# Four of 21 pixel columns of a patch sum multiplied as high and low fp32r parts, with GpSimd computing the low parts

## The chip, the core and the metric

One NeuronCore of a Trainium2 chip runs the whole program. Its engines are TensorE (PE; its weight loads are listed apart as PEld), VectorE (DVE), ScalarE (ACT), GpSimd (POOL) and SyncE (SP, which only issues DMAs here). The metric is the device time of one execution in microseconds (us), lower is better.

## The reference, cut to what matters

A vision transformer block on 128 images of 3 x 224 x 224. Each image is cut into 8 x 8 patches of 28 x 28 pixels; a patch is a vector of 2352 numbers, multiplied by a 128-column weight. Then comes attention over a sliding window, then a mixture of 16 experts (two per token) with a shared expert, then a feed-forward.

```python
patches = X.reshape(B, C, N_PATCHES, PATCH, N_PATCHES, PATCH)
patches = patches.transpose(0, 2, 4, 1, 3, 5).reshape(B, N_PATCHES * N_PATCHES, IN_D)
tokens = jnp.einsum('bpi,hi->bph', patches, W) + b      # <- the patch sum
tokens = tokens * pos_embed                             # with a class token in front
h = h + attention(layernorm(h))                         # window of 64, sigmoid output
h = h + experts_and_ff(layernorm(h))
```

## The kernel before

Three stages run one after the other. Stage 1, from about 20 to 490 us, makes the tokens, the attention and the routing; stage 2, to about 800 us, runs the experts; stage 3 adds up and runs the feed-forward. The change lies in stage 1 alone.

**Stage 1** goes through 16 groups of 512 tokens (8 images). A group's pixels are loaded by SP in two halves of four images. In SBUF 84 partitions hold channel and pixel row; three DVE copies per half (`move_block`, L940) bring the last 7 pixel columns of each row to the idle partitions, so that 21 pixel columns with 128 rows remain. The patch sum of a half is then 21 matmuls of 128 x 128 weights on 256 tokens, all into one bank, in six units: five "quads" of four pixel columns and one of a single column (`xlast`). ACT copies each unit into a dense buffer first (`copy_units`, L629: 1024 columns a quad); PE takes a unit when ACT has it (`patch`, L1430). All is fp32, and an fp32 matmul shows as two records in the trace.

**The order on each engine is written out by hand.** Each engine runs a `body(g)` per group, and group g+1's patch sum is laid between the steps of group g's attention. On PE a body is: transposes of the tokens (t1), units 0 to 2 of the next group, transposes of the normalised tokens `xh` (t2), unit 3, the scores, units 4 to 7, transposes of the attention weights `a_bd` (t3), unit 8, context, transposes of `z`, unit 9, the gates, units 10 and 11, the output projection and the ranks. Unit 4 is the last quad of the first half, unit 10 that of the second.

**DVE** takes the tokens from PE (`h`, L1074), makes their statistics, hands a variance to POOL (`var1`), moves a block, waits for POOL's `rstd1`, makes `xh` (L1013, four instructions), then `h2` of the group before (L1087), its statistics and `var2`, moves a block, then masks the scores (L1102) and does the softmax up to `a_bd` (L1121), then `z`, two blocks, and the routing from L1148 on. Nothing on DVE overtakes.

**POOL** has two jobs in stage 1 (`norms` and `scatter`): the powers `rstd1` (128 x 4) and `rstd2` (128 x 8) of each group (L867), and eight indirect DMAs per group that scatter the previous group's rows of `z` to DRAM (L883). ACT copies units, evacuates banks and does the exponentials.

`reload_x` on SP overwrites a half's pixels when ACT has copied its six units (`xact_ready`). PE tells ACT by `xunit_used` that a dense buffer is free again.

Of the kernel before, what the change touches and what calls it, by code (L numbers as in the profile page):

```python
# [62 lines left out]
UNITS = QUADS + 1  # L63
HALVES = 2
# [45 lines left out]
def build(nc, consts, x, tok_w, tok_b, cls_tok, pos, w_c, ln_g, ln_b, r_w, r_b, ew1, eb1, ew2, eb2,  # L110
          sw1, sb1, sw2, sb2, f_g, f_b, fw1, fb1, fw2, fb2, out):
    with ExitStack() as ctx:
# [30 lines left out]
        wp = sb("wp", [P, MAIN, D])  # L143
# [63 lines left out]
        xf = sb("xf", [P, QUADS * 4 * HTOK])  # L207
        xquad = [xf[:, u * 4 * HTOK:(u + 1) * 4 * HTOK].rearrange("p (q t j) -> p q t j", q=2, j=2) for u in range(QUADS)]
# [100 lines left out]
        xact_ready, block_moved, xunit_used = sem("xact_ready"), sem("block_moved"), sem("xunit_used")  # L309
        gap_zeroed_dve, gap_zeroed_pool = sem("gap_zeroed_dve"), sem("gap_zeroed_pool")  # L310
# [113 lines left out]
        def _(sp):  # L424
# [51 lines left out]
            sp.wait_ge(xact_ready, units_before(GROUPS - 1, 0))  # L476
# [11 lines left out]
            sp.wait_ge(xact_ready, units_before(GROUPS, 0))  # L488
# [103 lines left out]
        def _(act):  # L592
# [19 lines left out]
            for b in range(W_TILES):  # L612
                n = min(4, MAIN - 4 * b)
                act.wait_ge(wp_t, b + 1)
                act.activation(wp[:, 4 * b:4 * b + n].rearrange("p x h -> p (x h)"), bank[b][:, 0:n * P], ACT.Copy)\
                   .then_inc(wp_ready, 1)

            def copy_units(g, k, lo, hi):

                for n in range(lo, hi):  # L620
                    u, i = divmod(n, UNITS)
                    for j in range(len(BLOCKS)):
                        if 4 * i <= j * EXTRA < 4 * i + 4:
                            act.wait_ge(block_moved, g * (HALVES * len(BLOCKS)) + (u * len(BLOCKS) + j + 1))
# [3 lines left out]
                    if i < QUADS:  # L628
# [76 lines left out]
            def body(g, k, h, ahead=2, nt=GT, fill=False):  # L705
# [28 lines left out]
                high(10, 12)  # L734
# [122 lines left out]
        def _(pool):  # L857
# [15 lines left out]
            rstd(cls_var, 1, rstd1[:, 0:1], var1[:, 0:1], cls_rstd)  # L873

# [59 lines left out]
        def _(dve):  # L934
# [36 lines left out]
            dve.wait_ge(wp_t, W_TILES)  # L971
            zero_gap(dve, *DVE_GAPS[6], gap_zeroed_dve)
# [440 lines left out]
        def _(pe):  # L1413
# [308 lines left out]
```

## Time and profile before

| what | value |
|---|---|
| time of three runs, median (lowest to highest) | 946.31 us (944.3 to 947.87) |
| the profiled execution: its time, its span | 951.47 us, 949.6 us |
| PE, PEld, DVE, ACT, POOL busy (share of the span) | 92%, 84%, 71%, 63%, 47% |
| mean granted clock of PE | 0.983 |
| PE patch matmuls L1430, all 1344 records | 330.1 us busy |
| ACT unit copies L629, 160 | 174.2 us busy |
| POOL powers L867, 51; scatters L883, 130 | 88.9 us; 152.0 us busy |

A busy PE is not a PE at its peak: its records overlap, so the distance from one start to the next is the price of a matmul. Idle time of an engine counts where a later instruction on the longest path waits for it. The profiled execution is 5.2 us above the median of the three runs.

### The profile page before, as it was taken

What the parts mean: (1) busy time and instruction counts of PE and PEld (TensorE: products, weight loads), DVE (VectorE), ACT (ScalarE), POOL (GpSimd) and SP (SyncE); (2) the same over time, 40 slices, a digit from 0 to 9 for tenths busy, and PEclk for the clock granted to TensorE, in tenths of its full rate; (3) what the DMA queues carried; (4) which work ended last, traced back from release to release, by engine and by line L of the source; (5) the groups of instructions that cost most, each with busy time, mean ns of one, the idle gap of its engine ahead of it and who ended that gap; (6) DMA issues with size and microseconds to landing.
All of it is one profiled execution on the core that took longest, in us unless ns stands there. A gap on an engine that the chain in (4) does not pass through costs nothing. (4 is left out here: it accounts for less than half of the span.)

```text
span 949.6 us, 22343 instructions
## 1 busy us (share of the span) xinstructions
PE 874.9 (92%) x5920; PEld 794.7 (84%) x5920; DVE 677.5 (71%) x2257; ACT 595.1 (63%) x1064; POOL 444.1 (47%) x374
## 2 busy tenths in 40 slices
PE   2979999999999999998887999999999999799996
PEld 2768888888888888887776999999999998688885
DVE  8457778887788777786774677777777774776671
ACT  3536676766666676666763566666666665566664
POOL 7012245555555555554460565655655664322330
PEclk9989999999999999999998999999999999899999
DMA  9999999998888888845227888888888883233321
GB/s 225 217 204 206 230 249 245 241 236 228 227 218 221 224 219 227 226 156 174 89 101 212 239 251 250 248 249 252 249 248 238 234 233 112 68 97 101 100 85 44
DMA packets 193915, 186.96 MB, mean 197 GB/s; under 512 B 16413, under 2 KB 168314, under 8 KB 193626
## 3 DMA queue, kind: packets, MB, share of 16 engines
q1 hardware_dynamic: 183360, 166.78, 65.7%
q0 software_dynamic: 9376, 19.42, 6.1%
q10 hardware_dynamic: 1146, 0.39, 0.2%
q8 instruction: 12, 0.20, 0.1%
q14 instruction: 21, 0.17, 0.1%
HBM read 150.48 MB, written 36.04 MB: 196 GB/s over the span
## 5 line engine op out<-in xcount | busy, mean ns | idle before, releaser
L1430 PE MATMUL bank<-xf,wp 128*128 128x256 f32 x1280 | 311.1, 391 | 5.6 <-ACT xf L629 5.6
L1430 PEld LDWEIGHTS bank<-xf,wp 128*128 128x128 f32 x1280 | 236.0, 190 | 47.9 <-issue 4.5
L909 POOL DMA_INDIRECT y_tok<-region,dsti x160 | 164.8, 1030 | 132.8 <-DVE region L1253 96.8
L867 POOL TENSOR_TENSOR rstd<-var,neghalf 128x4 f32<-128x4 f32 (+2 forms) x51 | 88.9, 1743 | 281.0 <-DVE var L1022 144.3
L629 ACT ACTIVATE xf<-region 128x1024 f32<-128x1024 f32 x160 | 174.2, 1138 | 6.4 <-DVE region L940 6.4
L883 POOL DMA_INDIRECT z_rows<-z,posg x130 | 152.0, 1169 | 43.7 <-issue 43.4
L1621 PE MATMUL bank<-region 128*128 128x128 f32 x1280 | 155.8, 275 | 0.0
L1621 PEld LDWEIGHTS bank<-region 128*128 128x128 f32 x1280 | 149.9, 192 | 0.0
L940 DVE COPY region<-region 32x1792 f32<-32x1792 f32 x96 | 104.6, 1089 | 50.4 <-ACT hT L649 25.1
L790 ACT ACTIVATE region<-bank,cols 128x256 f32<-128x256 f32 x320 | 125.6, 476 | 21.0 <-PE bank L1610 20.3
L1610 PE MATMUL bank<-parts 128*128 128x256 f32 x960 | 133.8, 289 | 1.7 <-DVE parts L1272 1.7
L1610 PEld LDWEIGHTS bank<-parts 128*128 128x128 f32 x960 | 119.2, 190 | 2.2 <-issue 2.1
L780 ACT ACTIVATE region<-bank,cols 128x256 f32<-128x256 f32 x80 | 45.2, 565 | 93.8 <-PE bank L1599 92.7
L1669 PE MATMUL bank<-region 128*128 128x128 f32 x520 | 66.1, 278 | 0.0
L1669 PEld LDWEIGHTS bank<-region 128*128 128x128 f32 x520 | 62.9, 191 | 3.0
L1260 DVE CAST parts<-region 128x512 fp32r<-128x512 f32 x80 | 35.0, 437 | 41.3 <-DMA region<-in_L_ffn_ew 40.9
L1650 PE MATMUL bank<-parts,wparts 128*128 128x512 f32 (+1 forms) x204 | 51.8, 404 | 10.6 <-DVE parts L1363 10.6
L811 ACT ACTIVATE region<-bank,cols 128x512 f32<-128x512 f32 (+1 forms) x68 | 41.5, 659 | 31.6 <-PE bank L1650 31.6
L1262 DVE TENSOR_TENSOR parts<-region,parts 128x512 fp32r<-128x512 f32 x80 | 55.6, 695 | 2.7
L1650 PEld LDWEIGHTS bank<-parts,wparts 128*128 128x128 f32 x204 | 37.6, 195 | 21.0 <-DVE parts L1363 10.0
L1324 DVE SCALAR_TENSOR_TENSOR region<-region,w_all 128x128 f32<-128x128 f32 x130 | 43.0, 391 | 16.5 <-DMA region<-y_tok 7.8
L641 ACT ACTIVATE fm<-bank 128x512 f32<-128x512 f32 x16 | 9.6, 597 | 45.8 <-PE bank L1435 45.8
(179 smaller groups left out, 1250.8 us busy)
## 6 DMA issues: line engine op xcount, KB each, us to landing
region<-in_x SPq DMA_DIRECT2D x384, 196.0 KB
region<-in_L_ffn_ew SPq DMA_DIRECT2D x160, 256.0 KB, 3.7
region<-z_rows SPq DMA_DIRECT2D x80, 130.0 KB
region<-y_tok SPq DMA_DIRECT2D x16, 512.0 KB, 5.3
out<-region SPq DMA_DIRECT2D x65, 64.0 KB
ht_dram<-hT SPq DMA_DIRECT2D x16, 256.0 KB
r_dram<-rr SPq DMA_DIRECT2D x16, 256.0 KB
region<-ht_dram SPq DMA_DIRECT2D x16, 256.0 KB, 5.8
```

What stands on the lines that cost most here:

```text
L629: ins = act.activation(xquad[i].rearrange("p q t j -> p t q j"), src[:, :, 4 * i:4 * i + 4].rearrange("p t (q j) -> p t q j", j=2), ACT.Copy)
L790: act.activation(ehT[n % 2][:, c], bank[1 + c][:, 0:EROWS], ACT.Silu, bias=bias[c])\
L867: pool.tensor_tensor(dst, var, neghalf[:, 0:var.shape[1]], ALU.pow).then_inc(ready, 1)
L883: pool.indirect_dma_start(z_rows, bass.IndirectOffsetOnAxis(posg[k][:, n:n + 1], 0), z[k][:, t], None).then_inc(z_free[k], 16)
L909: pool.indirect_dma_start(y_tok, bass.IndirectOffsetOnAxis(dsti[n % 2][:, i:i + 1], 0), yout[n % 2][:, i], None).then_inc(y_free[n % 2], 16)
L940: dve.tensor_copy(dst, src).then_inc(block_moved, 1)
L1262: dve.tensor_tensor(w1l[n % 2], w1b[n % 4], w1h[n % 2], ALU.subtract).then_inc(w1l_ready, 1)
L1430: ins = pe.matmul(out_cols, wp[:, s], cols_in, start=s == 0, stop=s == MAIN - 1)
L1610: ins = pe.matmul(bank[1 + c][:, 0:EROWS], w[n % 2][:, c * P:(c + 1) * P], v[n % 2], start=i == 0, stop=i == len(terms) - 1)
L1621: ins = pe.matmul(bank[5 + n % 2][:, i * P:(i + 1) * P], ehT[n % 2][:, c, i * P:(i + 1) * P], w2b[n % 4][:, c], start=c == 0, stop=c == EC ...
L1650: ins = pe.matmul(dst, w[:, c * P:(c + 1) * P], v[:, 0:nt * P], start=i == 0, stop=i == len(terms) - 1)
L1669: ins = pe.matmul(bank[FFD_BANK[k]][:, t * P:(t + 1) * P], ffs[:, c, t * P:(t + 1) * P], fw2_t[:, c], start=c == 0 and t == 0, stop=c == E ...
```

## The change

The last quad of each half (unit 4 and unit 10, `SPLIT = 4`) is no longer one fp32 copy and four fp32 matmuls. ACT copies it to fp32r (`xhi`, `copy_high`), rounding the pixels. POOL subtracts: `xlo = x - xhi`, 128 x 1024 with two SBUF inputs (`low_part`). The weights of these four columns exist as `wph` and `wpl`, made once at the start by ACT and DVE. PE multiplies each of the four columns three times in fp32r: `wph*xhi`, `wph*xlo`, `wpl*xhi`, 12 matmuls in place of four. The two buffers and the split weights lie in `parts`, which stage 2 uses later. There are 32 low parts and 128 split columns in all (16 groups, two halves).

ACT makes the second half's high part before `take_a`; before the change that unit was copied after `take_z`. `reload_x` now waits for `xlo_ready` beside ACT's count. The diff, cut to its core:

```diff
-        xf = sb("xf", [P, QUADS * 4 * HTOK])
+        xf = sb("xf", [P, SPLIT * 4 * HTOK])
+        xhi, xlo = quad(parts, 0), quad(parts, 1)
+        wph, wpl = (parts[:, (16 + 4 * i) * P:(20 + 4 * i) * P].rearrange("p (s h) -> p s h", s=4) for i in range(2))
...
+        def split_pixels(k, u):
+            return half(k, u)[:, :, 4 * SPLIT:4 * SPLIT + 4].rearrange("p t (q j) -> p t q j", j=2)
+        def low_part(eng, g, k, u):
+            eng.wait_ge(xhi_ready, halves_before(g, u) + 1)
+            eng.tensor_tensor(xlo.rearrange("p q t j -> p t q j"), split_pixels(k, u),
+                              xhi.rearrange("p q t j -> p t q j"), ALU.subtract).then_inc(xlo_ready, 1)
...
             def reload_x(g, k, u):
-                sp.wait_ge(xact_ready, units_before(g - 2, u + 1))
+                sp.wait_ge(xact_ready, copied_before(g - 2, u + 1))
+                sp.wait_ge(xlo_ready, halves_before(g - 2, u + 1))
...
+            def copy_high(g, k, u):
+                act.wait_ge(block_moved, g * (HALVES * len(BLOCKS)) + (u + 1) * len(BLOCKS))
+                if u > 0 or not (isinstance(g, int) and g == 0):
+                    act.wait_ge(xunit_used, units_before(g, u - 1) + (SPLIT + 1))
+                act.activation(xhi.rearrange("p q t j -> p t q j"), split_pixels(k, u), ACT.Copy).then_inc(xhi_ready, 1)
...
                 take_s(g)
                 high(7, 9)
+                high(10, 11)
...
                 take_z(g, k, h, nt)
-                high(10, 12)
+                high(11, 12)
...
+            for u in range(HALVES):
+                low_part(pool, 0, 0, u)
...
-            def norms(g):
+            def norms(g, k, ahead=True):
                 rstd(var1_ready, g + 1, rstd1[:, :], var1[:, :], rstd1_ready)
+                if ahead:
+                    low_part(pool, g + 1, 1 - k, 0)
                 rstd(var2_ready, g + 1, rstd2[:, :], var2[:, :], rstd2_ready)
             def step(g, k, h):
-                norms(g)
-                scatter(g - 1, 1 - k)
+                norms(g, k)
+                scatter(g - 1, 1 - k, 2)
+                low_part(pool, g + 1, 1 - k, 1)
+                scatter(g - 1, 1 - k, GT, 2)
...
+            dve.wait_ge(wph_ready, 1)
+            dve.tensor_tensor(wpl.rearrange("p s h -> p (s h)"), bank[SPLIT][:, :], wph.rearrange("p s h -> p (s h)"),
+                              ALU.subtract).then_inc(wpl_ready, 1)
...
+                    if i == SPLIT:
+                        pe.wait_ge(xlo_ready, halves_before(g, u) + 1)
+                        for s in range(4):
+                            for w, v in ((wph, xhi), (wph, xlo), (wpl, xhi)):
+                                ins = pe.matmul(out_cols, w[:, s], v[:, s // 2, :, s % 2], start=False, stop=False)
```

On POOL, the first body of the loop over groups 2 to 13, before: `rstd` are the powers, `z_rows` the scatters of the group before.

```order
L867 TENSOR_TENSOR rstd<-var,neghalf 128x4 [waits var1_ready]
L867 TENSOR_TENSOR rstd<-var,neghalf 128x8 [waits var2_ready]
L877 REGISTER_ALU
L883 DMA z_rows<-z,posg 143104x130 [waits z_ready,pos_ready]
L883 DMA z_rows<-z,posg 143104x130 x7
```

The same place on POOL in the changed kernel; `parts<-region,parts` is a low part.

```order
L912 TENSOR_TENSOR rstd<-var,neghalf 128x4 [waits var1_ready]
L431 ISA
L432 TENSOR_TENSOR parts<-region,parts 128x256x2x2 [waits xhi_ready]
L912 TENSOR_TENSOR rstd<-var,neghalf 128x8 [waits var2_ready]
L924 REGISTER_ALU
L930 DMA z_rows<-z,posg 143104x130 [waits z_ready,pos_ready]
L930 DMA z_rows<-z,posg 143104x130 x3
L431 REGISTER_ALU
L432 TENSOR_TENSOR parts<-region,parts 128x256x2x2 [waits xhi_ready]
L930 DMA z_rows<-z,posg 143104x130 [waits z_ready,pos_ready]
L930 DMA z_rows<-z,posg 143104x130 x3
```

One low part stands between the two powers, the other between the fourth and the fifth scatter.

On PE, from the transposes of `xh` to unit 4 in the loop, before:

```order
L1435 MATMUL bank<-cst,xh 128x128 [waits xh_ready,th_ready]
L1435 MATMUL bank<-cst,xh 128x128 x3
L1426 REGISTER_ALU
L1430 MATMUL bank<-xf,wp 128x256 [waits xact_ready]
L1430 MATMUL bank<-xf,wp 128x256 x3
L1442 ISA [waits xT_ready]
L1444 MATMUL bank<-xs,fm 128x128 [waits dve_step]
L1444 MATMUL bank<-xs,fm 128x128 x3
L1426 REGISTER_ALU
L1430 MATMUL bank<-xf,wp 128x256 [waits xact_ready]
L1430 MATMUL bank<-xf,wp 128x256 x3
```

The same stretch of PE in the changed kernel:

```order
L1500 MATMUL bank<-cst,xh 128x128 [waits xh_ready,th_ready]
L1500 MATMUL bank<-cst,xh 128x128 x3
L1492 REGISTER_ALU
L1495 MATMUL bank<-xf,wp 128x256 [waits xact_ready]
L1495 MATMUL bank<-xf,wp 128x256 x3
L1507 ISA [waits xT_ready]
L1509 MATMUL bank<-xs,fm 128x128 [waits dve_step]
L1509 MATMUL bank<-xs,fm 128x128 x3
L1487 ISA
L1490 MATMUL bank<-parts 128x256 [waits xlo_ready]
L1490 MATMUL bank<-parts 128x256 x11
```

No step changed its place on PE; unit 4 became 12 matmuls and waits for POOL where it waited for ACT. DVE's order in the loop is unchanged.

## Rows read from the trace of the kernel before

**Rows 1.** The page's first line: busy us, share of the span, instructions.
```profile
PE 874.9 (92%) x5920; PEld 794.7 (84%) x5920; DVE 677.5 (71%) x2257; ACT 595.1 (63%) x1064; POOL 444.1 (47%) x374
```

**Rows 2.** Timeline, DVE: start us, busy us, line, tiles, count, [idle before <-releaser]; bodies 1, 14.
```profile
80.69 0.69 DVE L1074 TENSOR_TENSOR h<-bank,pos_t 128x512 f32<-128x512 f32 x1 [0.44 <-PE bank L1435]
...
422.05 0.68 DVE L1074 TENSOR_TENSOR h<-bank,pos_t 128x512 f32<-128x512 f32 x1
```

**Rows 3.** Timeline of PE in body 8.
```profile
264.35 5.57 PE L1430 MATMUL bank<-xf,wp 128*128 128x256 f32 x24
270.45 0.63 PE L1435 MATMUL bank<-cst,xh 128*128 128x128 f32 x4 [0.53 <-DVE xh L1013]
...
272.73 1.05 PE L1444 MATMUL bank<-xs,fm 128*128 128x128 f32 x8
...
275.85 3.77 PE L1430 MATMUL bank<-xf,wp 128*128 128x256 f32 x16
279.46 0.60 PE L1435 MATMUL bank<-cst,a_bd 128*128 128x128 f32 x4
...
284.83 0.96 PE L1462 MATMUL bank<-rw,hT 128*128 128x16 f32 x8
```

**Rows 4.** Timeline of DVE in the same body.
```profile
269.19 1.11 DVE L1013 TENSOR_SCALAR xh<-h,mv,rstd 128x128 f32<-128x128 f32 x4 [0.94 <-POOL rstd L867]
270.22 0.68 DVE L1087 SCALAR_TENSOR_TENSOR h<-fm,h 128x512 f32<-128x512 f32 x1
...
272.64 1.09 DVE L940 COPY region<-region 32x1792 f32<-32x1792 f32 x1
273.82 0.86 DVE L1102 TENSOR_TENSOR s_t<-bank,cst 64x256 f32<-64x256 f32 x2
...
278.41 0.85 DVE L1121 TENSOR_TENSOR a_bd<-s_t,rsm 64x256 f32<-64x256 f32 x2
...
284.10 1.09 DVE L940 COPY region<-region 32x1792 f32<-32x1792 f32 x1 [2.02 <-issue]
285.83 0.23 DVE L1148 TENSOR_TENSOR lg<-bank,rb 128x64 f32<-128x64 f32 x1 [0.64 <-PE bank L1462]
```

**Rows 5.** Timeline of POOL in the same body: first power, fourth scatter.
```profile
267.22 1.93 POOL L867 TENSOR_TENSOR rstd<-var,neghalf 128x4 f32<-128x4 f32 x1 [6.01 <-DVE var L1022]
...
279.97 1.02 POOL L883 DMA_INDIRECT z_rows<-z,posg  x1 [0.30 <-issue]
```

**Rows 6.** Timeline of PE in stage 2: twelve fp32r matmuls and what follows.
```profile
622.95 1.67 PE L1610 MATMUL bank<-parts 128*128 128x256 f32 x12
624.46 0.27 PE L1621 MATMUL bank<-region 128*128 128x128 f32 x1
```

**Rows 7.** Groups by line: ACT's copy of a quad; evacuations to f32 and fp32r.
```profile
L629 ACT ACTIVATE xf<-region 128x1024 f32<-128x1024 f32 x160 | 174.2, 1138 | 6.4 <-DVE region L940 6.4
...
L816 ACT ACTIVATE region<-bank,cols 128x512 f32<-128x512 f32 x16 | 12.4, 777 | 9.7 <-PE bank L1435 9.7
...
L817 ACT ACTIVATE parts<-bank,cols 128x512 fp32r<-128x512 f32 x16 | 12.3, 769 | 0.0
```

**Rows 8.** Timeline of POOL in stage 3: additions of two SBUF inputs, two sizes.
```profile
847.61 1.29 POOL L925 TENSOR_TENSOR region<-region 128x512 f32 x1 [1.45 <-DVE nmr L1358]
...
932.34 0.46 POOL L925 TENSOR_TENSOR region<-region 128x128 f32<-128x128 f32 x1 [3.49 <-DVE nmr L1358]
```

**Rows 9.** Stage 3: a POOL addition, the DVE instruction beside it, and all of that line (min/median/max ns).
```profile
816.00 1.43 POOL L925 TENSOR_TENSOR region<-region 128x512 f32<-128x512 f32 x1 [0.28 <-DVE nmr L1358]
...
816.21 1.38 DVE L1324 SCALAR_TENSOR_TENSOR region<-region,w_all 128x128 f32<-128x128 f32 x1
...
L1324 DVE SCALAR_TENSOR_TENSOR region<-region,w_all x130: 336/347/1384, 803.9 to 925.1; 128x128 f32<-128x128 f32 x130
```

**Rows 10.** A scatter on POOL and the L1013 instruction beside it; all of that line (ns).
```profile
465.81 0.96 POOL L883 DMA_INDIRECT z_rows<-z,posg  x1 [0.30 <-issue]
...
466.25 0.55 DVE L1013 TENSOR_SCALAR z<-h,mv,rstd 128x128 f32<-128x128 f32 x1
...
L1013 DVE TENSOR_SCALAR z<-h,mv,rstd x65: 336/342/550, 70.3 to 482.2; 128x128 f32<-128x128 f32 x65
```

**Rows 11.** Windows: stretch, its length, busy us per engine, granted clock, DMA share, GB/s.
```profile
447.40:449.40 2.00, 0.00 (x0) 0.03 (x1) 1.97 (x8) 1.97 (x4) 0.00 (x0) 1.00 0.94 288
450.30:453.60 3.30, 3.30 (x12) 2.63 (x11) 1.10 (x4) 1.94 (x4) 0.00 (x0) 0.50 0.95 392
472.70:474.20 1.50, 0.00 (x0) 0.00 (x0) 1.43 (x15) 0.74 (x3) 0.00 (x0) 0.98 0.48 178
474.20:477.50 3.30, 3.27 (x17) 3.08 (x18) 2.35 (x12) 0.93 (x2) 0.76 (x1) 0.50 0.02 7
```

More of the change, by code:

```diff
@@ L63 @@
 UNITS = QUADS + 1
+SPLIT = QUADS - 1
+COPIED = UNITS - 1
 HALVES = 2
@@ L140, in build @@
         pos_t = sb("pos_t", [P, D])
-        wp = sb("wp", [P, MAIN, D])
+        wp = sb("wp", [P, MAIN - 4, D])
         wc = sb("wc", [P, 2, D])
@@ L205, in build, with quad @@
         h2h, h2l = ([parts[:, 4 * W + (2 * c + u) * EROWS:4 * W + (2 * c + u + 1) * EROWS] for u in range(2)] for c in range(2))
-        xf = sb("xf", [P, QUADS * 4 * HTOK])
-        xquad = [xf[:, u * 4 * HTOK:(u + 1) * 4 * HTOK].rearrange("p (q t j) -> p q t j", q=2, j=2) for u in range(QUADS)]
+        def quad(buf, u):
+            return buf[:, u * 4 * HTOK:(u + 1) * 4 * HTOK].rearrange("p (q t j) -> p q t j", q=2, j=2)
+        xf = sb("xf", [P, SPLIT * 4 * HTOK])
+        xquad = [quad(xf, u) for u in range(SPLIT)]
+        xhi, xlo = quad(parts, 0), quad(parts, 1)
+        wph, wpl = (parts[:, (16 + 4 * i) * P:(20 + 4 * i) * P].rearrange("p (s h) -> p s h", s=4) for i in range(2))
+        assert 8 * HTOK == 16 * P and 24 * P == 4 * W + 4 * EROWS
         xlast = sb("xlast", [P, HTOK])
@@ L621, in copy_units @@
                     u, i = divmod(n, UNITS)
+                    if i == SPLIT:
+                        copy_high(g, k, u)
+                        continue
                     for j in range(len(BLOCKS)):
@@ L884, in scatter @@
                                                 z[k][:, t], None).then_inc(z_free[k], 16)
-            def norms(g):
+            def norms(g, k, ahead=True):
                 rstd(var1_ready, g + 1, rstd1[:, :], var1[:, :], rstd1_ready)
+                if ahead:
+                    low_part(pool, g + 1, 1 - k, 0)
                 rstd(var2_ready, g + 1, rstd2[:, :], var2[:, :], rstd2_ready)
             def step(g, k, h):
-                norms(g)
-                scatter(g - 1, 1 - k)
-            norms(0)
-            norms(1)
+                norms(g, k)
+                scatter(g - 1, 1 - k, 2)
+                low_part(pool, g + 1, 1 - k, 1)
+                scatter(g - 1, 1 - k, GT, 2)
+            norms(0, 0)
+            low_part(pool, 1, 1, 1)
+            norms(1, 1)
+            low_part(pool, 2, 0, 1)
             scatter(0, 0, 1)
-            groups(pool, 2, GROUPS, step)
+            groups(pool, 2, GROUPS - 2, step)
+            one(step, GROUPS - 2)
+            norms(GROUPS - 1, 1, ahead=False)
+            scatter(GROUPS - 2, 0)
             scatter(GROUPS - 1, 1, 1)
@@ L1425, in patch @@
                     u, i = divmod(n, UNITS)
-                    pe.wait_ge(xact_ready, units_before(g, u) + (i + 1))
                     out_cols = pa[:, u * HTOK:(u + 1) * HTOK]
-                    for s in range(4 * i, min(4 * i + 4, MAIN)):
-                        cols_in = xquad[i][:, s % 4 // 2, :, s % 2] if i < QUADS else xlast[:, :]
-                        ins = pe.matmul(out_cols, wp[:, s], cols_in, start=s == 0, stop=s == MAIN - 1)
+                    if i == SPLIT:
+                        pe.wait_ge(xlo_ready, halves_before(g, u) + 1)
+                        for s in range(4):
+                            for w, v in ((wph, xhi), (wph, xlo), (wpl, xhi)):
+                                ins = pe.matmul(out_cols, w[:, s], v[:, s // 2, :, s % 2], start=False, stop=False)
+                    else:
+                        pe.wait_ge(xact_ready, copied_before(g, u) + min(i, COPIED - 1) + 1)
+                        for s in range(4 * i, min(4 * i + 4, MAIN)):
+                            cols_in = xquad[i][:, s % 4 // 2, :, s % 2] if i < SPLIT else xlast[:, :]
+                            ins = pe.matmul(out_cols, wp[:, min(s, MAIN - 5)], cols_in, start=s == 0, stop=s == MAIN - 1)
                     ins.then_inc(xunit_used, 1)
```

22 lines of the change are left out of this document (17 added, 5 removed).

## The prediction

> **What bounds the kernel now.** I read the page's first line, then the starts of one DVE instruction that stands once per body, then one body engine by engine. By its busy share PE is the bound [rows 1], but a share does not say who waits. The bodies of stage 1 are alike: `h` starts at 80.69 us in body 1 and at 422.05 us in body 14 [rows 2], 341.4 us for 13 bodies, 26.26 us each. So the question is what sets 26.26 us.
>
> In body 8 PE does units 0 to 2 of the next group from 264.35 us and then stands 0.53 us, until DVE has `xh` [rows 3]. DVE in turn stood 0.94 us until POOL had `rstd1` [rows 4]. From there DVE has no idle time that counts: `xh` at 269.19, `h2` at 270.22, statistics, a block copy at 272.64, the masked scores at 273.82, the softmax, `a_bd` from 278.41 to 279.26 us [rows 4]. PE's scores start at 272.73 and end near 273.8, just as DVE is free for them. PE takes `a_bd` at 279.46 us [rows 3], 0.2 us after it is there: that is PE's only lag behind DVE in this stretch. Then PE leads: `a_bd`, unit 8, context, `z`, unit 9, gates at 284.83; DVE waits 0.64 us for the gates at 285.83 [rows 3, 4], does the routing and is then at the next `h`. So **the longest path is a ring**: DVE's routing and statistics, POOL's `rstd1`, DVE from `xh` to `a_bd`, PE from `a_bd` to the gates. Units 4 and 10, which change, are not in the ring: unit 4 lies beside DVE's softmax, with 0.2 us of play; unit 10 lies behind the gates, where PE has 0.53 us to spare. What lies in the ring is the stretch of DVE into which POOL's first low part falls.
>
> **The change part by part.**
>
> *PE.* 16 fp32 records, eight matmuls, take 279.46 - 275.85 = 3.61 us [rows 3], 451 ns a matmul. Twelve fp32r matmuls of 256 columns in stage 2 take 624.46 - 622.95 = 1.51 us [rows 6], 126 ns each, so three cost 378 ns. A split column saves 73 ns, a unit 0.29 us, all 128 columns 9.3 us. Stage 2 reads its 256 columns side by side; `xhi` and `xlo` are read with a step of two, and no row shows fp32r so. If that halved the rate, a matmul would cost about what an fp32 record does, 226 ns, and a unit 2.7 us in place of 1.8: 0.9 us more than before, of which 0.7 us past the play, in one unit per body. I take 126 ns and keep 0.7 us for the upper end. Of the saving, unit 4 can give 0.2 us per body (the play; behind that PE waits for `a_bd`) and unit 10 nothing: PE only waits longer for `xh`.
>
> *ACT.* The copy of a quad costs 1138 ns; writing fp32r costs what writing fp32 does, 769 against 777 ns [rows 7]. Nothing added. The moved copy of unit 10 goes into a wait of ACT for the transposes of `a_bd`: no cost. Queued behind it is `take_a`; it would be late only if `a_bd` were not.
>
> *POOL's price.* A low part is a subtraction of two SBUF inputs, 128 x 1024. Such an addition costs 1.29 us at 512 columns and 0.46 us at 128 [rows 8]: 2.16 ns a column, so 1.29 + 512 x 2.16 ns = 2.40 us. Its steps are those of ACT's quad copy, and I keep up to 2.85 us for them. I take 2.6 us. The Trainium skill (GPSIMD Engine Reference, section Elementwise — side-by-side cycle accounting) gives 4497 ns for 2048 columns; half is 2.25 us, an estimate, and the total would be some 5 us lower by it.
>
> *POOL's first low part.* It follows `rstd1`, which ends at 267.22 + 1.93 = 269.15 us [rows 5]; its input, the high part, is ACT's fourth copy after the tanh, done by then. At the same moment DVE starts `xh`, and then `h2`, with two SBUF inputs. In stage 3 a POOL addition from 816.00 to 817.43 held up the DVE instruction beside it, with two SBUF inputs as well: 1.38 us, ending 0.15 us after POOL's, where the median of its line is 0.347 us [rows 9]. So one of the two engines waits for the other's whole instruction. `h2` is of that kind. `xh` has one SBUF input and two columns of scalars; an instruction of its line took 0.55 us in place of 0.342 beside a scatter, ending at 466.80 us just behind POOL's at 466.77 [rows 10]. So I take `xh` as held too: whichever is first, three or four of its four instructions wait for POOL's 2.6 us, less 0.1 us of their own start. **Delay of DVE and of all behind it: 2.5 us** (2.75 with the long price; if `xh` were free and `h2` alone waited, 269.15 + 2.6 - 270.22 = 1.5 us, 1.3 with the short price). The Trainium skill (SBUF — State Buffer, section Who interferes with whom) says that `tensor_scalar` can enter a mode that takes the pair of ports shared with GpSimd, for the whole instruction. By that rule it is 2.5 us, without it 1.5; row 10 speaks for it with one case.
>
> The second power is asked for 2.5 us later, and POOL is free for it. The scores start late by as much, `a_bd` too. PE's 0.2 us of play is used up: +2.5 - 0.2 = 2.3 us per body.
>
> *POOL's second low part* starts after the fourth scatter, at 279.97 + 1.02 = 281.0 us [rows 5] (plus the common delay, as all below). DVE is copying a block and then waits for `hT`, 2.02 us, until 284.10 [rows 4]. The low part ends near 283.6 to 284.7; a copy held up by it still ends before or just behind the gates at 285.83. The four scatters behind it now lie beside DVE's routing, 2.6 us later than before; a collision with one costs some 0.2 us [rows 10]. PE needs the result at unit 10, from about 285.6 us: in time. I take 0.1 us per body, 0.7 at most. The next `rstd1` comes 6 us after the last scatter now [rows 5]: 3 us are left. SP's reload finds `xlo` done before ACT's last copy of either half.
>
> *PE's clock.* PE's wait for `xh` grows from 0.53 us by 2.5 and by unit 10's 0.29 to 3.3 us in every body. After 2.0 us without work (447.4 to 449.4) the granted clock was half for 3.3 us, while PE worked without a pause; after 1.5 us (472.7 to 474.2) again [rows 11]. Such a stretch loses up to 1.7 us of PE's work, and here it falls behind `xh`: transposes, unit 3, scores, all in the ring. Part will fall into the wait itself, and not every body need have it. I take two thirds: 1.1 us per body, from 0 to 1.7.
>
> *Which bodies.* Low parts for the next group run in bodies 0 to 14. In body 0 DVE waits for pixels anyway. 14 bodies pay. The split weights (one DVE and one ACT instruction) and the low parts of group 0 lie beside the first loads of pixels: nothing.
>
> **Sum.** 2.5 - 0.2 + 0.1 + 1.1 = 3.5 us per body, 14 x 3.5 = 49 us. Against the profiled execution's 951.5 us that is 1000.5; it lies 5.2 us above the median of the runs, and against that median, 946.3, the time is 995.
>
> **Rivals.**
>
> *The clock stays up* (the waits are too short or too spread): 2.4 us per body, 34 us, 980. For it: the mean granted clock of before is high although PE waits in every body. Against: rows 11.
>
> *`xh` is not held, `h2` alone is*: 1.5 - 0.2 + 0.1 = 1.4 us per body, 20 us, 966. For it: row 10 is one case beside a scatter, not beside a subtraction.
>
> *PE is the bound after all* (faster): POOL and DVE take turns inside an instruction, or POOL's low part falls where DVE needs nothing, `xh` is as early as before and the ring follows PE: 9.3 us less at most, 937. It decides where DVE's delay stays under the 0.2 us of play. Against: rows 9, and PE's wait for `xh`. With the ring as it is, only the 0.2 us are gained, 14 x 0.2 = 3 us, 943.5: no difference that can be told.
>
> *The split does not pay on PE* (the step of two halves fp32r's rate): 0.7 us per body more than in the sum, +10 us and the 0.2 us play, 1008; or POOL is so slow that PE waits for `xlo`: above 1016.
>
> **How the numbers follow.** Forecast 0.46; clock stays up 0.24; `h2` alone 0.14; PE the bound 0.07; play alone 0.06; slow split or slow POOL 0.03. Low end: `h2` alone with the short price, 1.3 - 0.2 + 0.1 = 1.2 us per body, 17 us, 963, and 3 us for the spread of the runs: 960. High end: 2.75 - 0.2 + 0.7 + 1.7 = 4.95 us per body, 69 us: 1016. About 0.8 lies between. A measurement of this kernel can tell about 0.5%, 5 us, from no change: faster by more 0.07, within 0.06, slower 0.87.
>
> **What would show it.** Right: L1013 for `xh` with a maximum far above 0.35 us, ending just behind a POOL subtraction of about 2.6 us; PE idle about 3 us before the transposes of `xh`, from DVE; bodies of 28.7 us (clock up) or 29.8 us; stretches of half clock all through stage 1; stages 2 and 3 as before; split matmuls 126 ns apart. Wrong: `xh` at its 1.1 us beside POOL's subtraction; bodies at 26 us or below; PE waiting at unit 4 or 10 for `xlo`. The prediction hangs on POOL's subtraction and DVE's `xh` and `h2` excluding each other.

## The result and the profile after

The changed kernel takes 1014.1 us (median; 1010.3 to 1019.7), the kernel before 947.8 us beside it on the same chip (944.0 to 953.5): a ratio of 1.0702, 95% interval 1.0672 to 1.0732, so 66 us **slower**. The forecast was 995 us in a range of 960 to 1016: the sign and the range hold, but a quarter of the loss was not in the sum. The profiled execution shown below took 1016.9 us with a span of 1015.1 us, against 951.5 and 949.6 us of before.

The first line of the page of after, to be set beside [rows 1] (busy us, share of the span, instructions), and its line of the granted clock:

```profile
span 1015.1 us, 22708 instructions
...
PE 915.6 (90%) x6048; PEld 835.4 (82%) x6048; DVE 753.1 (74%) x2258; ACT 595.0 (59%) x1064; POOL 525.8 (52%) x406
...
PEclk9899999999999999999999899999999999899999
```

ACT has not changed. DVE is busy 76 us longer with one instruction more, which says that instructions of it stood while they counted as busy; POOL has 82 us more work; PE is busy 41 us longer although it was to get shorter.

Body 8 of after, engine by engine, answers to [rows 3 to 5]. Timeline of POOL (start us, busy us, line, tiles, count, [idle before <-releaser]); L912 is the power, L432 a low part, L930 a scatter:

```profile
299.84 1.93 POOL L912 TENSOR_TENSOR rstd<-var,neghalf 128x4 f32<-128x4 f32 x1 [6.13 <-DVE var L1081]
301.76 2.38 POOL L432 TENSOR_TENSOR parts<-region,parts 128x1024 fp32r<-128x1024 f32 x1
...
314.64 1.02 POOL L930 DMA_INDIRECT z_rows<-z,posg  x1 [0.30 <-issue]
315.69 2.43 POOL L432 TENSOR_TENSOR parts<-region,parts 128x1024 fp32r<-128x1024 f32 x1
```

Timeline of DVE in the same body, and one line of after by its source (count: minimum/median/maximum in ns):

```profile
301.81 3.18 DVE L1072 TENSOR_SCALAR xh<-h,mv,rstd 128x128 f32<-128x128 f32 x4 [0.94 <-POOL rstd L912]
304.91 0.68 DVE L1146 SCALAR_TENSOR_TENSOR h<-fm,h 128x512 f32<-128x512 f32 x1
...
308.49 0.86 DVE L1161 TENSOR_TENSOR s_t<-bank,cst 64x256 f32<-64x256 f32 x2
...
313.08 0.85 DVE L1180 TENSOR_TENSOR a_bd<-s_t,rsm 64x256 f32<-64x256 f32 x2
...
315.07 3.08 DVE L1190 TENSOR_SCALAR rs<-rstd 128x4 f32<-128x4 f32 x1
...
325.73 0.35 DVE L1234 TENSOR_TENSOR pp<-bank,base 128x64 f32<-128x64 f32 x2 [0.25 <-PE bank L1541]
```

```profile
L1072 DVE TENSOR_SCALAR xh<-h,mv,rstd x4: 334/335/2412, 301.8 to 304.6; 128x128 f32<-128x128 f32 x4
```

Timeline of PE in the same body; L1490 is a split unit, L1500 the transposes of `xh` and `a_bd`, L1533 to L1541 the ranks of the routing:

```profile
305.13 0.63 PE L1500 MATMUL bank<-cst,xh 128*128 128x128 f32 x4 [2.34 <-DVE xh L1072]
...
308.21 2.97 PE L1490 MATMUL bank<-parts 128*128 128x256 f32 x12
311.00 0.61 PE L1495 MATMUL bank<-xlast,wp 128*128 128x256 f32 x2
...
315.06 0.60 PE L1500 MATMUL bank<-cst,a_bd 128*128 128x128 f32 x4
...
321.24 2.99 PE L1490 MATMUL bank<-parts 128*128 128x256 f32 x12
...
325.39 0.19 PE L1533 MATMUL bank<-m,pref 128*128 128x64 bf16 x1
```

The low part starts at 301.76, the first of the four `xh` instructions 0.05 us later, and that one takes 2.412 us instead of 0.335: it ends at 304.22, POOL at 304.13. The other three and `h2` then run at their usual price. `xh` takes 3.18 us where it took 1.11 [rows 4], and PE stands 2.34 us where it stood 0.53 [rows 3]. The twelve split matmuls take 311.00 - 308.21 = 2.79 us, 233 ns each. `a_bd` is there at 313.93 us, and PE takes it at 315.06, 1.1 us late; it was 0.2 [rows 3, 4].

To see every body I cut each of bodies 1 to 14 at the starts and ends that the timelines of before and after share, and took the mean over the 14 (us; the last piece of body 14 is longer in every kernel):

| piece of the ring | before | after | difference |
|---|---|---|---|
| `h` to `xh` (statistics, `rstd1`) | 4.38 | 4.38 | 0 |
| `xh` | 1.12 | 3.18 | +2.06 |
| end of `xh` to masked scores | 3.51 | 4.52 | +1.01 |
| masked scores to end of `a_bd` | 5.44 | 5.45 | 0 |
| end of `a_bd` to PE taking it | 0.20 | 1.12 | +0.92 |
| PE from `a_bd` to the gates | 5.37 | 5.37 | 0 |
| gates to logits `lg` | 1.00 | 1.00 | 0 |
| routing, to the next `h` | 5.53 | 6.06 | +0.53 |
| body | 26.56 | 31.08 | +4.52 |

14 x 4.52 = 63 us of the 65.5 us between the spans. Four pieces grew. The second of them is not alike in all bodies: nine bodies have +1.3 to +1.6 us, five (3, 5, 8, 10, 12) nothing. Windows of after show why (stretch, its length, busy us of PE, PEld, DVE, ACT, POOL, granted clock, DMA share, GB/s), the first two in body 9, the others in body 8:

```profile
332.50:334.90 2.40, 0.03 (x1) 0.00 (x0) 2.40 (x5) 0.00 (x0) 1.54 (x1) 1.00 0.99 212
334.90:338.30 3.40, 3.25 (x10) 2.81 (x11) 3.16 (x12) 2.13 (x4) 1.01 (x1) 0.51 0.28 59
...
303.00:305.20 2.20, 0.07 (x1) 0.10 (x2) 2.20 (x5) 0.00 (x0) 1.13 (x1) 1.00 0.98 216
305.20:308.60 3.40, 3.40 (x22) 3.08 (x23) 3.08 (x13) 2.68 (x4) 1.23 (x1) 1.00 0.26 52
```

In body 9 the clock falls to the lower level as PE comes back from its wait, and the transposes, unit 3 and the scores, all in the ring, run at half speed; in body 8, after a wait nearly as long, it does not. The length of the wait alone does not decide: body 3 waits longest, 2.74 us, and keeps the clock, and six of the nine that lose it wait 2.3 us. Why these nine stays open.

The fall of the clock also shifts what the second low part meets. In a body that loses it DVE is 1.6 us later by the end of `a_bd` and POOL only 0.3, so the subtraction starts beside the normalisation of `z` and not behind it. Body 9, POOL, DVE and PE:

```profile
345.89 2.42 POOL L432 TENSOR_TENSOR parts<-region,parts 128x1024 fp32r<-128x1024 f32 x1
...
345.50 3.67 DVE L1072 TENSOR_SCALAR z<-h,mv,rstd 128x128 f32<-128x128 f32 x4
...
349.67 0.60 PE L1500 MATMUL bank<-cst,z 128*128 128x128 f32 x4
```

`z` takes 3.67 us here, and 1.11 in body 8; so it is, 3.2 to 3.7 us, in all nine bodies that lose the clock. Yet the way to the gates stays at 5.37 us in all 14: `z` is done at 349.17, and PE, 1.1 us late with `a_bd`, takes it only 0.5 us after that.

### The profile page after: what moved, and what is told of

Read it like the earlier page. It is cut to its first block and busy times, and to the rows that moved or that the text cites. A ratio compares the mean times of both kernels' runs of the same rounds, so it can differ in the third digit from the quotient of the medians.

```text
span 1015.1 us, 22708 instructions
## 1 busy us (share of the span) xinstructions
PE 915.6 (90%) x6048; PEld 835.4 (82%) x6048; DVE 753.1 (74%) x2258; ACT 595.0 (59%) x1064; POOL 525.8 (52%) x406
## 5 line engine op out<-in xcount | busy, mean ns | idle before, releaser
L1495 PE MATMUL bank<-xf,wp 128*128 128x256 f32 x1024 | 258.9, 405 | 6.1 <-ACT xf L673 6.1
L1495 PEld LDWEIGHTS bank<-xf,wp 128*128 128x128 f32 x1024 | 199.2, 200 | 43.8 <-issue 4.9
L912 POOL TENSOR_TENSOR rstd<-var,neghalf 128x4 f32<-128x4 f32 (+2 forms) x51 | 88.9, 1743 | 243.0 <-DVE var L1081 115.0
L930 POOL DMA_INDIRECT z_rows<-z,posg x130 | 156.5, 1204 | 43.6 <-issue 42.9
L673 ACT ACTIVATE xf<-region 128x1024 f32<-128x1024 f32 x128 | 139.8, 1137 | 5.7 <-DVE region L996 5.7
L1676 PE MATMUL bank<-parts 128*128 128x256 f32 x960 | 133.8, 289 | 1.3 <-DVE parts L1331 1.3
L996 DVE COPY region<-region 32x1792 f32<-32x1792 f32 x96 | 108.3, 1128 | 18.4 <-DMA region<-in_x 9.2
L1676 PEld LDWEIGHTS bank<-parts 128*128 128x128 f32 x960 | 119.2, 190 | 1.8 <-issue 1.6
L1490 PE MATMUL bank<-parts 128*128 128x256 f32 x384 | 95.3, 417 | 0.0
L432 POOL TENSOR_TENSOR parts<-region,parts 128x1024 fp32r<-128x1024 f32 x32 | 76.9, 2403 | 21.9 <-ACT parts L657 21.6
L1490 PEld LDWEIGHTS bank<-parts 128*128 128x128 f32 x384 | 76.2, 205 | 6.4
```

Of the source, the lines that this page charges most:

```text
L912: pool.tensor_tensor(dst, var, neghalf[:, 0:var.shape[1]], ALU.pow).then_inc(ready, 1)
L930: pool.indirect_dma_start(z_rows, bass.IndirectOffsetOnAxis(posg[k][:, n:n + 1], 0), z[k][:, t], None).then_inc(z_free[k], 16)
L996: dve.tensor_copy(dst, src).then_inc(block_moved, 1)
L1490: ins = pe.matmul(out_cols, w[:, s], v[:, s // 2, :, s % 2], start=False, stop=False)
L1495: ins = pe.matmul(out_cols, wp[:, min(s, MAIN - 5)], cols_in, start=s == 0, stop=s == MAIN - 1)
L1676: ins = pe.matmul(bank[1 + c][:, 0:EROWS], w[n % 2][:, c * P:(c + 1) * P], v[n % 2], start=i == 0, stop=i == len(terms) - 1)
```

## The experiments

Two theories were to be told apart for each piece. For `xh`: DVE stands as long as POOL subtracts (theory), or something else delays it. For PE's lag and the routing: the step of two columns in `xhi` and `xlo` halves fp32r's rate (theory), or PE waits for something that POOL or ACT delivers late. The means over bodies 1 to 14 of all runs that follow, in the pieces of the table above:

| run | to `xh` | `xh` | to scores | to `a_bd` | PE lag | to gates | to `lg` | routing | body | time us |
|---|---|---|---|---|---|---|---|---|---|---|
| before | 4.38 | 1.12 | 3.51 | 5.44 | 0.20 | 5.37 | 1.00 | 5.53 | 26.56 | 947.8 |
| after | 4.38 | 3.18 | 4.52 | 5.45 | 1.12 | 5.37 | 1.00 | 6.06 | 31.08 | 1014.1 |
| no gap | 4.38 | 3.48 | 5.20 | 5.45 | 0.06 | 6.08 | 1.00 | 5.64 | 31.27 | 1018.7 |
| first low part small | 4.38 | 1.11 | 3.51 | 5.44 | 1.12 | 5.37 | 1.00 | 6.07 | 28.01 | 965.3 |
| no gap, both small | 4.38 | 1.12 | 3.51 | 5.44 | 0.06 | 5.43 | 1.00 | 5.59 | 26.52 | 944.4 |
| early place | 4.79 | 1.12 | 3.51 | 5.44 | 1.12 | 5.37 | 1.00 | 6.11 | 28.46 | 974.6 |
| first low part twice | 4.38 | 5.37 | 5.71 | 5.45 | 1.11 | 5.37 | 1.00 | 6.05 | 34.45 | 1069.6 |
| no gap, written in order | 4.36 | 3.47 | 4.96 | 5.44 | 0.05 | 5.43 | 1.15 | 5.62 | 30.49 | 1004.8 |
| no gap, second small | 4.38 | 3.45 | 4.84 | 5.45 | 0.05 | 5.43 | 1.00 | 5.47 | 30.08 | 999.9 |
| early, no gap, in order | 5.89 | 1.12 | 3.51 | 5.45 | 0.05 | 5.43 | 1.75 | 5.65 | 28.84 | 981.5 |

**First low part small.** It is done on 2 of 256 tokens, so that its wait and its place stay and its length goes.

```diff
+            n = 2 if u in (0,) and not (isinstance(g, int) and g == 0) else HTOK
-            eng.tensor_tensor(xlo.rearrange("p q t j -> p t q j"), split_pixels(k, u),
-                              xhi.rearrange("p q t j -> p t q j"), ALU.subtract).then_inc(xlo_ready, 1)
+            eng.tensor_tensor(xlo.rearrange("p q t j -> p t q j")[:, 0:n], split_pixels(k, u)[:, 0:n],
+                              xhi.rearrange("p q t j -> p t q j")[:, 0:n], ALU.subtract).then_inc(xlo_ready, 1)
```

> Edit: the first low part of each group (the one between the two powers) subtracts 2 of 256 tokens, so the first half's low pixels are left out of the sum; waits, counts and PE's work stay. Theory (POOL's whole subtraction holds xh up): xh is back at 1.1 us, PE waits for it no more than 0.5 us, no half clock in the loop; the lag behind a_bd stays at 1.1 us and the routing's 0.5 us too: bodies of 28.0 us, 14 x 1.45 = 20 us above before, about 968 us. Rival (PE's longer split units are the main cost, and xh waits for the ring as a whole): the time stays above 1000 us.

965.3 us. Body 8 of this run, POOL and then DVE:

```profile
276.17 0.20 POOL L433 TENSOR_TENSOR parts<-region,parts 128x8 fp32r<-128x8 f32 x1
```

```profile
276.22 1.11 DVE L1073 TENSOR_SCALAR xh<-h,mv,rstd 128x128 f32<-128x128 f32 x4 [0.94 <-POOL rstd L913]
277.25 0.68 DVE L1147 SCALAR_TENSOR_TENSOR h<-fm,h 128x512 f32<-128x512 f32 x1
...
280.84 0.86 DVE L1162 TENSOR_TENSOR s_t<-bank,cst 64x256 f32<-64x256 f32 x2
```

`xh` is back at 1.11 us and the scores come 3.51 us behind it in all 14 bodies: with the 2.06 us the 1.01 us of the clock go as well, 3.07 us a body. PE's lag and the routing stay at 1.12 and 6.07 us, so these two do not come from the first low part.

**First low part twice.** A dose of the same cause:

```diff
+            if u == 0:
+                eng.tensor_tensor(xlo.rearrange("p q t j -> p t q j"), split_pixels(k, u),
+                                  xhi.rearrange("p q t j -> p t q j"), ALU.subtract).then_inc(xlo_again, 1)
+                eng.wait_ge(xlo_again, g + 1)
```

> A dose test: GpSimd does the first low part of each group twice in a row (same operands, same result, a wait between the two), all else as in the changed kernel. Theory (DVE's normalisation of xh stands still as long as GpSimd's subtraction runs): a second run of 2.4 us adds 2.4 us to xh, 3.2 to about 5.6 us a group, and the longer idle of TensorE lets the clock fall in nearly every group (9 of 14 did), +0.5 us a group; 14 x 2.9 = 41 us, about 1055 us. Rival (xh starts late or slow for another reason, and the subtraction only happens to lie there): the second subtraction runs beside DVE or behind it, xh stays at 3.2 us and the time at 1014 to 1018 us.

1069.6 us, 14 more than expected. Body 8 of this run, POOL and then DVE:

```profile
329.90 2.37 POOL L434 TENSOR_TENSOR parts<-region,parts 128x1024 fp32r<-128x1024 f32 x1
332.35 2.37 POOL L437 TENSOR_TENSOR parts<-region,parts 128x1024 fp32r<-128x1024 f32 x1
```

```profile
329.94 5.37 DVE L1077 TENSOR_SCALAR xh<-h,mv,rstd 128x128 f32<-128x128 f32 x4 [0.94 <-POOL rstd L917]
```

`xh` grows by 2.19 us, near the 2.37 us of the second subtraction: the first `xh` instruction takes 2.41 us beside the first subtraction, the second 2.52 us beside the second. In this run every body has the piece to the scores at 5.6 us or more, 2.2 us a body where I had put 1.5. PE waits 4.5 to 4.9 us there, and the lower level lasts longer than in the changed kernel; in body 8 (columns as in the windows above):

```profile
333.19:340.01 6.82, 4.55 (x14) 3.82 (x15) 5.31 (x15) 2.68 (x4) 3.84 (x2) 0.50 0.08 18
```

The rival, that `xh` is late for another reason, falls.

**The early place.** ACT copies the high part of the first half ahead of the tanh, and POOL subtracts ahead of the first power; the step of two stays.

```diff
-                high(4, 5)
...
+                high_next(4, 5)
...
+            copy_units(1, 1, 4, 5)
...
-                rstd(var1_ready, g + 1, rstd1[:, :], var1[:, :], rstd1_ready)
                 if ahead:
                     low_part(pool, g + 1, 1 - k, 0)
+                rstd(var1_ready, g + 1, rstd1[:, :], var1[:, :], rstd1_ready)
```

> Edit: ACT makes the first half's high part right after unit 0, before the tanh, and POOL subtracts before the first power instead of behind it, beside DVE's h (one input in PSUM) and statistics (one input). Pixels keep the step of two. Theory (only DVE instructions of two SBUF inputs or of L1072's kind exclude POOL): xh is back at 1.1 us, rstd1 at most 0.3 us later, no half clock; the lag behind a_bd 1.1 us and the routing 0.5 us stay: bodies of 28.0 to 28.3 us, 968 to 972 us. Rival (any long POOL subtraction costs DVE its length): 1010 us or above.

974.6 us, 2.6 us above the expectation. Body 8, POOL and then DVE:

```profile
274.80 2.44 POOL L432 TENSOR_TENSOR parts<-region,parts 128x1024 fp32r<-128x1024 f32 x1 [3.36 <-ACT parts L657]
277.34 1.94 POOL L913 TENSOR_TENSOR rstd<-var,neghalf 128x4 f32<-128x4 f32 x1
```

```profile
276.61 0.65 DVE L1082 TENSOR_SCALAR var<-mv 128x4 f32<-128x4 f32 x1
...
279.31 1.12 DVE L1073 TENSOR_SCALAR xh<-h,mv,rstd 128x128 f32<-128x128 f32 x4 [0.94 <-POOL rstd L913]
```

The same subtraction of the same length now costs 0.41 us a body and not 3.07: it lies beside the batch statistics, which keep their usual price, and only its last half microsecond counts: it holds the small `var` instruction (0.65 us; 0.17 in the body of after), and the power stands behind it on POOL. So it is the place that costs, not the work.

**No gap.** High and low parts are laid out pixel by pixel, so that PE reads its 256 columns side by side.

```diff
-        xhi, xlo = quad(parts, 0), quad(parts, 1)
+        def flat(buf, u):
+            return buf[:, u * 4 * HTOK:(u + 1) * 4 * HTOK].rearrange("p (q j t) -> p q t j", q=2, j=2)
+        xhi, xlo = flat(parts, 0), flat(parts, 1)
```

> Edit: the high and low pixels lie token by token without a gap, so that PE reads its 256 columns side by side; all else as in the changed kernel. Theory (step of two halves fp32r's rate): twelve split matmuls take about 1.5 us from start to next start in place of 2.81; PE's lag behind a_bd goes from 1.12 us back to 0.1 to 0.2; if the routing's extra 0.53 us comes from PE's longer unit 10, it goes too. xh stays 2.06 us longer, held by POOL. PE's wait for xh grows from 2.3 to about 3.6 us, so half clock in nearly every body, 1.6 us each. Per body +2.06 - 0.1 + 1.6 = 3.6 us, 14 bodies 50 us: about 998 us. Rival (the split matmuls are slow because both operands lie in one buffer, or by their weight loads, not by the step): they stay at 2.8 us and the time at 1014 us. Second rival (the routing's 0.53 us comes from scatters that now lie beside it): that part stays.

1018.7 us: the time missed the expectation by 20 us, the pieces that it was made for did not. Body 8, PE; then POOL's subtraction and ACT's copy of the high part by their source (ns), first as they were in after; then POOL's second subtraction; then DVE's normalisation of `z`:

```profile
307.73 1.68 PE L1493 MATMUL bank<-parts 128*128 128x256 f32 x12
309.25 0.59 PE L1498 MATMUL bank<-xlast,wp 128*128 128x256 f32 x2
```

```profile
L432 POOL TENSOR_TENSOR parts<-region,parts x32: 2369/2412/2437, 28.9 to 499.5; 128x1024 fp32r<-128x1024 f32 x32
...
L435 POOL TENSOR_TENSOR parts<-region,parts x32: 2792/2868/3824, 29.6 to 501.8; 128x1024 fp32r<-128x1024 f32 x32
```

```profile
L657 ACT ACTIVATE parts<-region x32: 1107/1129/1144, 26.2 to 497.8; 128x1024 fp32r<-128x1024 f32 x32
...
L660 ACT ACTIVATE parts<-region x32: 1994/2012/2041, 26.9 to 499.7; 128x1024 fp32r<-128x1024 f32 x32
```

```profile
314.26 2.88 POOL L435 TENSOR_TENSOR parts<-region,parts 128x1024 fp32r<-128x1024 f32 x1 [0.41 <-ACT parts L660]
```

```profile
313.48 3.74 DVE L1075 TENSOR_SCALAR z<-h,mv,rstd 128x128 f32<-128x128 f32 x4
```

Twelve split matmuls now take 309.25 - 307.73 = 1.52 us, 127 ns each, which is the price of stage 2 [rows 6]; with the gap it was 233 ns. PE's lag falls from 1.12 to 0.06 us and the routing from 6.06 to 5.64: both theories on PE's two pieces are decided, but for 0.11 us of the routing's 0.53, which stay and may be the second rival's. Only the layout differs, POOL and ACT are later than in after, not earlier, and the lag is gone all the same. What ate the gain is on the other side of the buffer: ACT and POOL now jump between pixels with every element they write, and the copy takes 2.01 us instead of 1.13, the subtraction 2.87 instead of 2.41 (medians). `xh` is held longer, the clock falls in 13 of 14 bodies, and the second subtraction starts together with the last instruction that normalises `z`, which then takes 2.97 us. `z` feeds the gates: +0.71 us. In the changed kernel `z` was held as well, in nine bodies, but PE's lag hid it; here the lag is gone.

Body 1 is the one that keeps the clock. ACT had the high part late there, and the subtraction fell beside `h2` and its statistics. POOL, then DVE:

```profile
85.03 3.61 POOL L435 TENSOR_TENSOR parts<-region,parts 128x1024 fp32r<-128x1024 f32 x1 [0.90 <-ACT parts L660]
```

```profile
85.20 0.68 DVE L1149 SCALAR_TENSOR_TENSOR h<-fm,h 128x512 f32<-128x512 f32 x1
```

`h2` was not held; POOL took 0.74 us more than its median. The `var` behind the statistics was held, 1.32 us, and the scores came 1.1 us later than before the change, at the full clock.

**No gap, second low part small** (2 of 256 tokens; the first whole) was made for that last reading.

```diff
+            n = 2 if u == 1 and not (isinstance(g, int) and g == 0) else HTOK
```

> Parts without a gap as in the run of 1018.7 us, and the second low part of each group done on 2 of 256 tokens, so that its time is gone (the output is not the reference's); the first is whole. There, the gates came 0.7 us a group later than in the changed kernel. Theory: the second subtraction (2.87 us) lay across the fourth normalisation of z, which stood 2.97 us; without it a_bd to gates goes back from 6.08 to 5.4 us, 14 x 0.65 = 9 us less, about 1009 us. Rival (the later gates come from ACT's longer copies or from TensorE): a_bd to gates stays at 6.1 us and the time at 1018 us.

999.9 us. The way to the gates is back from 6.08 to 5.43 us, as expected, 14 x 0.65 = 9 us. The run gained 10 us more: 0.36 us a body in the piece to the scores, where two bodies fewer lost the clock, 0.17 in the routing (0.10 of it the last piece of body 14) and 0.03 in `xh` are 8 of them; no expectation had these.

**No gap, both low parts small.** With the edits of both runs PE has all that the change gives it, and POOL holds nobody. Most of both low parts is left out:

```diff
+            n = 2 if u in (0, 1) and not (isinstance(g, int) and g == 0) else HTOK
```

> Edit: pixels without a gap, and both low parts of each group on 2 of 256 tokens (low pixels left out): what PE alone gains. Theory (the ring through DVE's xh and a_bd and PE's gates is the bound): xh 1.1 us, PE's lag behind a_bd 0.1 us, routing as before: bodies of 26.4 us, 946 us, at most 3 us below before; PE's saving shows as a longer wait for xh, 0.5 us more. Rival (PE is the bound): 128 split columns x 73 ns = 9 us below before, 938 us.

944.4 us, a body of 26.52 us against 26.56. PE in body 8 of this run:

```profile
264.60 0.63 PE L1504 MATMUL bank<-cst,xh 128*128 128x128 f32 x4 [0.98 <-DVE xh L1076]
...
267.68 1.68 PE L1494 MATMUL bank<-parts 128*128 128x256 f32 x12
269.19 0.59 PE L1499 MATMUL bank<-xlast,wp 128*128 128x256 f32 x2
```

PE waits 0.98 us for `xh` instead of 0.53: the time that the split saves on PE comes back as waiting, and the rival that PE is the bound (937 us) falls. It also bounds what a better version could gain: with the low parts' cost taken out altogether a body is 0.04 us shorter, 0.6 us in 14, and the one run's 944.4 us lies inside the spread of the kernel before (944.0 to 953.5). No gain is shown.

**No gap, written in order.** ACT and POOL walk their output as it lies in memory, on top of the layout without a gap.

```diff
-            eng.tensor_tensor(xlo.rearrange("p q t j -> p t q j"), split_pixels(k, u),
-                              xhi.rearrange("p q t j -> p t q j"), ALU.subtract).then_inc(xlo_ready, 1)
+            eng.tensor_tensor(xlo.rearrange("p q t j -> p q j t"), split_pixels(k, u).rearrange("p t q j -> p q j t"),
+                              xhi.rearrange("p q t j -> p q j t"), ALU.subtract).then_inc(xlo_ready, 1)
...
-                act.activation(xhi.rearrange("p q t j -> p q t j"), split_pixels(k, u), ACT.Copy).then_inc(xhi_ready, 1)
+                act.activation(xhi.rearrange("p q t j -> p q j t"), split_pixels(k, u).rearrange("p t q j -> p q j t"), ACT.Copy).then_inc(xhi_ready, 1)
```

> As the run with high and low parts laid out without a gap (1018.7 us), but ACT's copy and GpSimd's subtraction step through their output in the order in which it lies in memory (pixel, then token) instead of jumping between two pixels. Theory: what made that run slow was the jumping output (ACT's copy 2.01 instead of 1.13 us, GpSimd's subtraction 2.87 instead of 2.41 us); with the output in order both come back to about 1.13 and 2.41 us, xh to 3.2 us, fewer groups lose the clock, while TensorE keeps its lag of 0.06 us behind a_bd: a group of about 29.5 to 30.3 us against 26.5, 985 to 998 us. Rival (the longer stride of the input costs it, or the layout itself): the two stay at 2.0 and 2.9 us and the time at 1015 to 1020 us.

1004.8 us, and the expectation is missed. The copy and the subtraction in this run by their source (ns):

```profile
L660 ACT ACTIVATE parts<-region x32: 2064/2131/2147, 26.5 to 489.2; 128x1024 fp32r<-128x1024 f32 x32
```

```profile
L435 POOL TENSOR_TENSOR parts<-region,parts x32: 2834/2992/3829, 29.1 to 492.2; 128x1024 fp32r<-128x1024 f32 x32
```

Neither comes back to 1.13 and 2.41 us. So "it is the jumping output that costs" was wrong: with the output in order and the input jumping 28 pixels, a whole row of a patch, with every element, it is as slow. Common to both slow runs is that one side jumps with each element; in after both sides move in pairs of neighbours. That is an inference from three layouts, not a test of its own. The Trainium skill (GPSIMD Engine Reference, section Performance pitfalls for Q7 kernels) gives some 50% more for reads in steps of over 8 bytes. Here the read in steps of 112 bytes costs POOL 24% more than the one in pairs, and a jumping output costs 19%, of which that row says nothing. Against the run without the gap 9 of the 14 us come from the gates, 6.08 to 5.43: the second subtraction starts behind `z` and holds a small copy.

**Early place, no gap, written in order** puts the two remedies together, with the whole computation; its diff is that of the early place and of the run just told.

> The run before with the early place of the first low part (974.6 us: high part copied before the tanh, subtraction ahead of the first power) and the parts without a gap, written in order. All of the computation is done. Theory: the terms add up: rstd 0.4 us later, xh 1.1 us, no lag of TensorE behind a_bd, routing 5.6 us instead of 6.1: a group of 27.0 us, 951 us; up to 27.6 us, 960 us, if the second low part lies across the normalisation of z, as it did without the gap. Rival (the place and the layout do not add up, since without a gap GpSimd's subtraction stays at 2.9 us and the copy at 2.0 us): rstd 1.3 to 1.8 us later, 965 to 972 us. Faster than the kernel before only if the subtraction hides behind the batch statistics: 944 to 946 us, which I do not expect.

981.5 us (976.3 to 984.7), a ratio of 1.0337, 95% interval 1.0267 to 1.0407, over the kernel before: the remedies do not add up, and the rival was too low as well. Body 8: ACT's copy, POOL's first subtraction and power, DVE:

```profile
278.08 2.13 ACT L660 ACTIVATE parts<-region 128x1024 fp32r<-128x1024 f32 x1
```

```profile
280.30 2.95 POOL L435 TENSOR_TENSOR parts<-region,parts 128x1024 fp32r<-128x1024 f32 x1 [2.21 <-ACT parts L660]
283.36 1.94 POOL L916 TENSOR_TENSOR rstd<-var,neghalf 128x4 f32<-128x4 f32 x1
```

```profile
296.54 3.63 DVE L1194 TENSOR_SCALAR rs<-rstd 128x4 f32<-128x4 f32 x1
```

The copy takes 1.0 us longer than with the early place alone and the subtraction 0.5 us, and `rstd1` comes 1.5 us later than before the change, where it was 0.4. The second subtraction holds a 128 x 4 instruction for 3.6 us, the block copies behind it come late, and DVE reaches the logits 0.75 us later.

None of the runs that do all of the work is faster than the kernel before, and the run with both low parts small says that a better place for them could win some 0.6 us by the bodies, less than a measurement of this kernel can tell from no change.

## Why the prediction was right, and where its size was not

*What bounds the kernel* was right. Bodies of the ring add up to 63 of 65.5 us, and with PE relieved of all that the split can save it waits 0.98 us for DVE.

*The first low part holds `xh`*: right, and with the mechanism as predicted, the first of four instructions for POOL's whole length and the others behind it. Its size was 2.06 us, not 2.5: the subtraction took 2.38 us (median 2.41) where I took 2.6 (my 2.40 us from [rows 8] was the better figure; the extra for steps was not there as long as both sides move in pairs), and the first `xh` instruction does its own 0.34 us within that. The rule of the Trainium skill (SBUF — State Buffer, section Who interferes with whom) that `tensor_scalar` can take the shared ports for a whole instruction agrees with the 2.41 us. The rival with `h2` alone held (966 us) falls, since `xh` was held. That `h2` excludes POOL in the same way, the other half of what the prediction hangs on, was not shown. In stage 3 an instruction of that kind was held [rows 9]; but here `h2` starts behind POOL's end (304.91 and 304.13 us), and in body 1 without the gap, where it lay beside the subtraction, it took its 0.68 us and POOL 3.61.

*The clock*: right, 1.01 us a body against 1.1, after waits of 2.3 to 2.5 us and not of 3.3. It came in 9 of 14 bodies with 1.3 to 1.6 us each, and went with the wait when the first low part was made small.

*The second low part*: +0.1 expected, nothing found, but not for the reason given. In the five bodies that keep the clock it holds L1190 for some 3.1 us, in DVE's time before `hT`, as the prediction had it for a block copy. In the nine that lose the clock it holds an instruction of `z` for 2.4 to 2.9 us, which the prediction did not see. That this costs nothing is luck: the slow split makes PE 1.1 us late, so PE asks for `z` after it is done. In the run without the gap PE is on time, and the hold costs 0.71 us.

*PE*: **this is the step that failed.** "I take 126 ns and keep 0.7 us for the upper end." A split matmul with a step of two took 233 ns, so twelve cost 2.79 us where the four fp32 columns cost 1.80 (four of the 451 ns of [rows 3]): the change makes PE's units 1.0 us longer, not 0.29 shorter. The -0.2 of the sum became +0.92 us. The mechanism, the step of two, stood in the prediction as a rival with a chance of 0.03, and with nearly its price (+0.7); what I had not seen is that it hits twice. "Unit 10 nothing" rested on PE's wait for `xh`, but between unit 10 and that wait stand the ranks of the routing, for which DVE waits: L1533 starts at 325.39 us, DVE's L1234 stands 0.25 us for it, and the routing is 0.53 us longer. Without the gap this is down to 0.1.

So: 2.06 + 1.01 + 0.92 + 0.53 = 4.52 us a body, 14 x 4.52 = 63 us, where the sum had 2.5 - 0.2 + 0.1 + 1.1 = 3.5 and 49 us. Of the 14 us between, 1.65 us a body too little went to PE and 0.6 too much to the other terms. That the median lies inside the range, 2 us below its end, is luck in part. The upper end of 4.95 us kept the -0.2 that a slow split takes away, and it counted 0.7 us once, though PE and the second low part were each given up to 0.7. If that 0.7 is PE's, PE cost 0.95 us more than that end gave it; POOL's hold and the clock each stayed 0.69 us below theirs.

## What to carry to other kernels

An idle engine's time is not free where its instruction excludes another engine's: ask first what the neighbour does in that stretch. The same subtraction cost 3.07 us a body beside `xh` (1.01 of it by the clock), 0.41 beside batch statistics, and nothing beside `z` as long as the reader of `z` came later still; when that reader was made faster, 0.71. A price read from one stage holds for that stage's layout; where the change reads with another step, the doubtful price belongs into every place where the instruction stands, and each such place needs the next reader behind it, not only the next wait of its own engine.

## What was not expected of the hardware

- fp32r matmuls of 256 columns: 127 ns each with the columns side by side, 233 ns with a step of two.
- A copy of 1024 fp32 elements to fp32r on ACT takes 1.13 us when it reads and writes pairs of neighbours, 2.01 us when the output jumps with each element and 2.13 when the input does; a subtraction on POOL 2.41, 2.87 and 2.99 us (medians).
- The smallest DVE instruction is held like a large one: 128 x 4 elements stood for 3.08 and 3.63 us beside subtractions of 2.43 and 2.98 us on POOL, starting 0.6 us before the subtraction's record does.
- Not every DVE instruction is held: batch statistics beside a subtraction kept their price, and `h2`, with two SBUF inputs, took 0.68 us beside one of 3.61 us.
